# Relative logits stored head by head, and a reordered way from the second job to the heads, in a macaron block on eight cores

## The chip, the cores and the metric

The kernel runs on all 8 cores of one Trainium2 chip. Cores 0 to 3 lie on one die, 4 to 7 on the other. Each core has half of one of four sequences and works alone. The time of a run is that of its slowest core, in device microseconds; the kernel before takes 191.99 us (median of three runs, 191.76 to 192.21).

## What is computed

A macaron block: half a mixture-of-experts layer, attention with learned relative positions, and half the same layer again, all in float32. x is 4 sequences of 512 tokens of 128 columns.

```python
x = x + 0.5 * ffn(layernorm(x))
x = x + attn(layernorm(x))
x = x + 0.5 * ffn(layernorm(x))
# ffn: 8 experts (width 352), weights of the top 2 of a softmax over 8 gates, and a shared expert (width 192):
#   y = sum_e comb[:, e] * ((silu(x @ w1[e]) * (x @ w3[e])) @ w2[e]) + shared(x)
# attn: 16 heads of 8 columns
#   logits[h, i, j] = q[h, i] . k[h, j] / sqrt(8) + pos[h, i, j]
#   pos = (unscaled query) . rel_emb[h, j - i + 99] for |j - i| <= 99, and -1e8 outside
#   softmax over j, times v, times proj_w.T, plus bias
```

As far keys count for nothing, a core needs for its 256 tokens the keys of 256 + 100. The relative logits pair its queries with tokens of another place in the batch (the reference reshapes queries by length and batch), so a core also computes the queries of two further tiles, called afar.

## The kernel before

The tokens are tiles of 128: two of the core's own (0, 1), a halo tile of 100 (2) and two afar (3, 4). The feed-forward layer runs in three jobs: job 0 over afar and halo (356 columns), job 1 over the own tiles (256), and, after attention, job 2 over the own tiles. This document calls them job 1, job 2 and job 3 in that order. A job has 24 units of up to 128 hidden rows: per unit six matmuls of float32r (`up`, L983 to L987: high times high, low times high, high times low, for w1 and w3), the activation on ScalarE (L825), the product on VectorE (L697), the weighing with the expert's weight on GpSimd (L549), and the down matmul (L1020), five units later. Three units of each four experts join the last 96 rows of one expert with 32 rows of another; they need a copy of weight rows on ScalarE (`join`, L853).

One list of steps, `STEPS`, made by `all_steps()`, sets the order of work on every engine: each engine walks it and takes the steps that it has a part in, so moving a step in the list moves it in each engine's queue. Waits are semaphores written by hand.

Between the jobs and the heads stand:

- In the rounds of job 2, two *pieces* a round: PE multiplies the afar queries with the embeddings of two heads (L1071), ScalarE copies the 2 x 199 columns from PSUM to `rl` (`piece`, L901). `rl` is laid out [group of 4 heads, column, head in group], so one head's columns lie 16 bytes apart. SyncE writes each group of four heads to a scratch tensor in DRAM (L500, 128 runs of 3680 bytes), and reads back with a row step one shorter than written, which shifts each row by one column: the band (L511). A read covers 16 partitions; there are 8 for each tile of queries. The buffer `band` was w1 and w3 before; GpSimd fills it with -1e8 in nine clears, and what lies outside 16-row groups is that fill.
- After job 2: `drain` (ScalarE copies the sum out of PSUM), `back` (two transposes), `add`, statistics (`stat`, `variance`) on VectorE, `rsqrt` on GpSimd (L536), `scale` (L623), `turned` (two transposes and a copy), `proj` q and k (L1045), split into high and low (`hi` ScalarE L887, `lo` VectorE L714), `pick` (L1054, L1055: matmuls that bring heads into rows; q copied by ScalarE L893, k by VectorE L720), `v` (L1062, L726).
- The heads: 32 scores, n = 0 to 31, 16 for each tile of queries. `dot` (L1092) gives logits over 228 (tile 0) or 328 keys (tile 1); `score` (L740) on VectorE adds the band and takes the maximum of each row in one instruction; `low` subtracts, on VectorE for even n (L748) and on GpSimd for odd n (L570); `turn` (L1105) transposes in blocks of 128; `exp` on ScalarE (L908); `pv` (L1127). In group g of four heads the list holds the dots and scores of g, the turns of g - 1 and the products of g - 2. Near the end, tile 0's result is turned back, projected, normalised and flipped (L960) while tile 1's heads run.
- `warm` steps are transposes of the identity on PE (L948) into a bank that nobody reads. `function` steps are tiny activations on ScalarE (L831) that fetch a table: 1 the exponential's, 2 the sigmoid's.

The read of the band on VectorE and the steps behind job 2:

```python
skew[qt][:, h // 4, :, h % 4]
...
    steps += [("drain", 1), ("function", 1), ("warm", 3, DOT_BANK), ("back", 1), ("warm", 6, DOT_BANK)] + [("add", 1, t) for t in JOBS[1]]
```

## Time and profile before

| | before |
|---|---|
| time, median of 3 runs | 191.99 us |
| the profiled execution: its time | 192.32 us |
| its span (core 1, the slowest) | 190.5 us |
| spans of the eight cores | 185.7 to 190.5 us |
| busy: PE, VectorE, ScalarE, GpSimd | 165.6, 96.5, 94.6, 85.8 us |
| mean granted clock of the cores | 0.924 to 0.966 |

The rows further down are from one profiled execution. A matmul's end is modelled, and each runs on for some 0.17 us after the next may start, so the distance between starts tells PE's pace. "Idle before" is the time an engine stood before an instruction, and behind the arrow is who released it. PEclk is the granted clock of TensorE as a share of 2.4 GHz. PE is matmuls, DVE is VectorE, ACT is ScalarE, POOL is GpSimd, SP is SyncE.

### The profile page before, as it was taken

The page shows a single profiled execution, that of the slowest core. Times are in us where ns is not written, and L with a number is a line of the kernel's source. Part 1 is how long each engine was busy: PE and PEld are TensorE (multiplying, and loading weights), DVE is VectorE, ACT ScalarE, POOL GpSimd, SP SyncE. Part 2 cuts the span into 40 slices and gives each one's busy share as a digit, 9 for nine tenths or more (in the row PEclk, how much of TensorE's full clock was granted, in tenths as well). Part 3 has the DMA queues.
Part 4 walks back from the last instruction along what each step waited for, and adds up shares of the span by engine and source line. Part 5 has one row for each costly group of instructions (what it writes and reads, how often), then busy time and mean ns, then how long its engine had stood idle before and what let it go on. Part 6 is the DMA issues. An engine that isn't in the chain of part 4 may idle for free.

```text
span 190.5 us, 3337 instructions; the slowest of 8 cores (185.7 to 190.5 us)
## 1 busy us (share of the span) xinstructions
PE 165.6 (87%) x1090; PEld 136.7 (72%) x1090; DVE 96.5 (51%) x279; ACT 94.6 (50%) x221; POOL 85.8 (45%) x117
## 2 busy tenths in 40 slices
PE   0395999999999999999996869999649789999992
PEld 0293988888888799877985735556426579999981
DVE  1428544746998384122315596797481139223331
ACT  3246257577844355999722424345235315464430
POOL 3283387747899765434413022132130010766560
PEclk9999589999999999999999995557996999999998
DMA  5999940000000000065699999000000000000000
GB/s 103 249 298 327 325 156 3 0 3 0 0 5 0 0 0 3 16 281 230 265 143 133 130 131 129 5 0 3 0 0 3 0 2 0 5 0 0 3 2 28
DMA packets 7009, 14.20 MB, mean 75 GB/s; under 512 B 976, under 2 KB 3856, under 8 KB 6864
## 3 DMA queue, kind: packets, MB, share of 16 engines
q1 hardware_dynamic: 6704, 13.88, 30.0%
q8 instruction: 9, 0.15, 0.4%
q10 hardware_dynamic: 288, 0.11, 0.2%
q14 instruction: 8, 0.07, 0.2%
HBM read 10.09 MB, written 3.90 MB: 73 GB/s over the span
## 4 chain that ended last, share of the span: by engine, by line
PE 68%; DVE 8%; issue 8%; ACT 5%; DMA 4%; SPq 3%; POOL 2%; DVEq 0%; ACTq 0%; POOLq 0%
PE bank L1020 16%; PE bank L983 10%; PE bank L987 9%; PE bank L984 9%; PE bank L1105 7%; DMA band<-w_in 4%; PE bank L1002 4%; PE bank L1127 3%; PE bank L1092 2%; ACT rl L901 2%; DVE weight L740 1%; PE bank L1071 1%; PE bank L1054 1%; DVE sc L740 1%; PE bank L948 1%
## 5 line engine op out<-in xcount | busy, mean ns | idle before, releaser
L549 POOL TENSOR_TENSOR g<-g,weight 128x256 f32<-128x256 f32 (+1 forms) x66 | 53.7, 832 | 42.8 <-DVE g L697 17.6
L983 PE MATMUL bank<-xhi,w_hi 128*128 128x256 f32 (+1 forms) x144 | 56.4, 392 | 3.3 <-DVE g L697 2.3
L697 DVE TENSOR_TENSOR g<-th,bank 128x256 f32<-128x256 f32 (+1 forms) x66 | 29.5, 452 | 45.2 <-ACT th L825 42.7
L825 ACT ACTIVATE th<-bank 128x256 f32<-128x256 f32 (+1 forms) x72 | 29.8, 418 | 39.4 <-PE bank L987 37.8
L1020 PE MATMUL bank<-g,w 128*128 128x256 f32 (+1 forms) x144 | 47.5, 415 | 0.1
L987 PE MATMUL bank<-xlo,w_hi 128*128 128x256 f32 (+1 forms) x144 | 44.2, 307 | 0.0
L984 PE MATMUL bank<-xhi,w_lo 128*128 128x256 f32 (+1 forms) x144 | 44.1, 306 | 0.0
L983 PEld LDWEIGHTS bank<-xhi,w_hi 128*128 128x128 f32 x144 | 28.3, 197 | 8.3 <-DVE g L697 2.8
L984 PEld LDWEIGHTS bank<-xhi,w_lo 128*128 128x128 f32 x144 | 28.3, 197 | 3.3 <-issue 0.4
L987 PEld LDWEIGHTS bank<-xlo,w_hi 128*128 128x128 f32 x144 | 28.0, 194 | 0.1
L1020 PEld LDWEIGHTS bank<-g,w 128*128 128x128 f32 x144 | 22.7, 191 | 1.6 <-POOL g L549 0.8
L908 ACT ACTIVATE g<-bank 128x256 f32<-128x256 f32 (+1 forms) x32 | 13.4, 437 | 18.0 <-PE bank L1105 17.1
L536 POOL TENSOR_TENSOR rstd<-ve,mhalf 128x3 f32<-128x3 f32 (+2 forms) x6 | 4.2, 708 | 22.4 <-DVE ve L614 22.4
L740 DVE CUSTOM_DVE_ANT_0 weight<-bank,band 128x328 f32<-128x328 f32 x16 | 11.3, 747 | 5.5 <-PE bank L1092 5.5
L901 ACT COPY rl<-bank 128x398 f32<-128x398 f32 x16 | 12.8, 915 | 0.1
L570 POOL TENSOR_SCALAR weight<-weight,smax 128x328 f32<-128x328 f32 x8 | 4.9, 613 | 14.7 <-DVE smax L740 14.7
L960 PE MATMUL bank<-ident,xn 128*128 128x128 f32 x7 | 1.9, 351 | 10.7 <-DVE xn L623 10.6
L1127 PE MATMUL bank<-g,v 128*32 128x128 f32 (+1 forms) x160 | 11.0, 359 | 0.0
L1002 PE MATMUL bank<-ident,spread 128*128 128x128 f32 x56 | 10.7, 288 | 0.0
L948 PE MATMUL bank<-ident 128*128 128x128 f32 x77 | 10.6, 274 | 0.0
L570 POOL TENSOR_SCALAR sc<-sc,smax 128x228 f32<-128x228 f32 x8 | 3.8, 475 | 14.9 <-DVE smax L740 14.9
L799 ACT CAST w_hi<-band 128x384 fp32r<-128x384 f32 (+3 forms) x16 | 7.7, 507 | 4.7 <-DMA band<-w_in 4.6
(104 smaller groups left out, 226.3 us busy)
## 6 DMA issues: line engine op xcount, KB each, us to landing
rel_rows<-rl SPq DMA_DIRECT2D x8, 460.0 KB, 2.9
band<-rel_rows SPq DMA_DIRECT2D x9, 215.0 KB, 13.5
band<-w_in SPq DMA_DIRECT2D x10, 192.0 KB, 6.9
sc<-pick_in SPq DMA_DIRECT2D x1, 1024.0 KB, 11.7
w<-w_in SPq DMA_DIRECT2D x2, 384.0 KB, 8.2
band<-w_in SPq DMA_DIRECT2D x2, 256.0 KB, 7.7
w<-w_in SPq DMA_DIRECT2D x1, 512.0 KB, 9.7
band<-w_in SPq DMA_DIRECT2D x2, 224.0 KB, 8.8
```

The source lines that it names most:

```text
L549: nc.gpsimd.tensor_tensor(gc[0:m, at, 0:w], g[0:m, n % G_RING, 0:w], weight[0:m, UNITS[u][0][0], 0:w], ALU.mult).then_inc(s_gc, 1)
L697: nc.vector.tensor_tensor(to, th[0:m, n % TH_RING, 0:w], h3, ALU.mult).then_inc(s_g, 1)
L740: nc.vector.tensor_tensor_reduce(scored(n), bank[:, DOT_BANK + n % ROWS_OF_HEADS, 0:count], skew[qt][:, h // 4, :, h % 4], 1.0, -3e38, ALU ...
L825: nc.scalar.activation(th[0:m, n % TH_RING, 0:w], bank[0:m, b1, c1:c1 + w], ACT.Silu).then_inc(s_th, 1)
L901: nc.scalar.copy(*piece_move(m)).then_inc(s_rl, 1)
L908: nc.scalar.activation(pT[:, n % PT_RING, 0:w], bank[:, TURN_BANK + n % 2, 0:w], ACT.Exp, scale=-1.0).then_inc(s_pT, 1)
L983: mm(out, hi_w[:, cols], hi_x, start=True, stop=False)
L984: mm(out, lo_w[:, cols], hi_x, start=False, stop=False)
L987: ins = mm(out, hi_w[:, cols], lo_x, start=False, stop=True)
L1002: ins = nc.tensor.transpose(bank[:, b, i * P:(i + 1) * P], comb[:, i, e:e + 1].broadcast_to([P, P]), ident[:])
L1020: mm(bank[:, Y_BANK, 0:w], w2[0:m, u, :], hidden, start=(u == 0), stop=(u == NU - 1)).then_inc(s_y, 1)
L1127: ins = mm(bank[VW * row:VW * (row + 1), O_BANK[part], j * P:(j + 1) * P], v[0:m, kt, n % H, :], pT[0:m, n % PT_RING, kt * P:(kt + 1) * P] ...
```

## The change

1. The scratch rows of relative logits are laid out head by head, each with 128 columns of -1e8 on both sides. The padding is written by four DMAs early on, from a part of `band` that GpSimd fills at the start; the nine clears and the two fills of `rl` are gone. `rl` is [head, column] without padding, so piece copies write contiguous columns. The shift of one column a row is made in writing (step ROW + 1), and the band of a query tile is read by one DMA over 128 partitions. A score reads contiguous columns.
2. The norm of job 2's result goes tile by tile (norms 3 and 4; later norms move up by one).
3. k is projected and picked ahead of q. The values come after the first four dots and scores. The fill of tile 1's score buffer and `xb` move into the first head groups on GpSimd; the fill of tile 0's moves from round 30 to 24.
4. The last joined unit moves one place up, ahead of the last unit of expert 7, in all three jobs.
5. Warm steps: one instead of three transposes behind each of five down matmuls, others redistributed.
6. `function` 2 moves behind tile 1's turned heads.

```diff
-            UNITS += [[(e0 + i - 1, 2 * P, REST), (e0 + 3, 2 * P + (i - 1) * THIRD, THIRD)]]
+            UNITS.insert(len(UNITS) - (e0 + i == E - 1), [(e0 + i - 1, 2 * P, REST), (e0 + 3, 2 * P + (i - 1) * THIRD, THIRD)])
...
-GROUP = 16
-QL = GROUP
-QP = QL + NREL + QL - 1
+PAD = P
+QP = PAD + NREL + PAD
 ROW = H * QP
-QS = P * (ROW + 4)
+QS = P * (ROW + 1)
...
+            steps += {0: [("v", 1), ("warm", 8, COOL_BANK)], 1: [("fill", 1)], 2: [("xb",)]}.get(g, [])
...
-                steps += [("function", 2)] if n + 2 == QT * H else []
...
-    tail = [("oback", *KEEPS[2]), ("onorm", *KEEPS[2]), ("oturn", last), ("oturned", last), ("oproj", last), ("oadd", last),
+    tail = [("oback", *KEEPS[2]), ("onorm", *KEEPS[2]), ("oturn", last), ("oturned", last), ("function", 2), ("oproj", last), ("oadd", last),
...
     for i in range(2 * NU, 2 * NU + DOWN_LAG):
-        rounds[i].append(("warm", 3, DOT_BANK, 2 * NU - 3))
+        rounds[i].append(("warm", 1, DOT_BANK, 2 * NU - 3))
...
-    steps += [("drain", 1), ("function", 1), ("warm", 3, DOT_BANK), ("back", 1), ("warm", 6, DOT_BANK)] + [("add", 1, t) for t in JOBS[1]]
-    steps += [("stat", 3, t) for t in JOBS[1]] + [("variance", 3), ("warm", 6, DOT_BANK)] + [("rsqrt", 3), ("warm", 6, DOT_BANK)]
-    steps += [("scale", 3), ("warm", 2, DOT_BANK), ("turned", 1), ("warm", 4, DOT_BANK)]
-    steps += [("proj", "q"), ("proj", "k"), ("warm", 2, DOT_BANK)]
-    steps += [("pick", what, half) for half in range(2) for what in ("q", "k")] + [("v", 1), ("warm", 3, DOT_BANK)]
+    steps += [("drain", 1), ("function", 1), ("warm", 3, DOT_BANK), ("back", 1), ("warm", 8, DOT_BANK)]
+    for n, t in ((3, 0), (4, 1)):
+        steps += [("add", 1, t), ("stat", n, t), ("variance", n), ("rsqrt", n)]
+    steps += [("warm", 12, DOT_BANK), ("scale", 3), ("scale", 4), ("turned", 1), ("warm", 4, DOT_BANK), ("proj", "k"), ("proj", "q"), ("warm", 9, DOT_BANK)]
+    steps += [("pick", what, half) for half in range(2) for what in ("k", "q")]
...
-            return (rl[:, j, QL:QL + NREL, row:row + 2].rearrange("p w r -> p r w"),
+            return (rl[:, 4 * j + row:4 * j + row + 2, :],
...
+            sp.wait_ge(s_neg, 1)
+            for qt in range(QT):
+                for c0 in (0, PAD + NREL):
+                    dst = bass.AP(scratch.tensor, scratch.offset + qt * QS + c0, [[ROW + 1, P], [QP, H], [1, PAD]])
+                    sp.dma_start(dst, band[:, 2 * WUP:2 * WUP + H * PAD].rearrange("p (h w) -> p h w", h=H)).then_inc(s_pad, 16)
...
-                    dst = bass.AP(scratch.tensor, scratch.offset + qt * QS + j * 4 * QP, [[ROW + 4, P], [1, 4 * QP]])
-                    sp.dma_start(dst, rl[:, j].rearrange("p q r -> p (q r)")).then_inc(s_rw[qt][j], 16)
-            sp.wait_ge(s_neg, len(CLEAR_AT))
+                    dst = bass.AP(scratch.tensor, scratch.offset + qt * QS + 4 * j * QP + PAD, [[ROW + 1, P], [QP, 4], [1, NREL]])
+                    sp.dma_start(dst, rl[:, 4 * j:4 * j + 4, :]).then_inc(s_rw[qt][j], 16)
+            for done in s_wlo:
+                sp.wait_ge(done, len(PARTS))
+            sp.wait_ge(s_pad, 16 * 2 * QT)
             for qt in range(QT):
                 for written in s_rw[qt]:
                     sp.wait_ge(written, 16)
...
+                src = bass.AP(scratch.tensor, scratch.offset + qt * QS + PAD - 1 + WIN_AT[qt], [[ROW, P], [QP, H], [1, KEYS[qt][1]]])
+                sp.dma_start(skew[qt], src).then_inc(s_sk[qt], 16)
...
-                                               skew[qt][:, h // 4, :, h % 4], 1.0, -3e38, ALU.add, ALU.max,
+                                               skew[qt][:, h, :], 1.0, -3e38, ALU.add, ALU.max,
...
-                n = 2 + i
-                pe.wait_ge(s_xn, tiles_before(n + 1))
-                for a in range(len(NORMS[n])):
-                    ins = nc.tensor.transpose(bank[:, b, a * P:(a + 1) * P], xn[:, n % 2, a, :], ident[:])
+                tiles = [(2, a) for a in range(len(NORMS[2]))] if i == 0 else [(3, 0), (4, 0)]
+                for a, (n, at) in enumerate(tiles):
+                    pe.wait_ge(s_xn, tiles_before(n + 1))
+                    ins = nc.tensor.transpose(bank[:, b, a * P:(a + 1) * P], xn[:, n % 2, at, :], ident[:])
```

## Rows read from the trace of the kernel before

**Rows 1.** Cores: span in us, mean granted TensorE clock

```profile
core 1: 190.5 us, clock 0.924
...
core 3: 185.7 us, clock 0.966
```

**Rows 2.** Core 1 by stage: length, busy us (count), PEclk, DMA share, GB/s

```profile
78.00:92.00 14.00, 13.49 (x84) 11.26 (x83) 3.61 (x9) 13.85 (x26) 6.04 (x9) 1.00 0.53 208
99.00:110.00 11.00, 8.61 (x67) 7.44 (x66) 5.13 (x15) 4.28 (x8) 1.78 (x4) 1.00 1.04 135
110.00:114.00 4.00, 2.60 (x12) 1.58 (x12) 4.00 (x16) 0.76 (x3) 1.42 (x3) 0.98 1.08 135
114.00:131.00 17.00, 17.00 (x122) 9.94 (x120) 12.62 (x45) 7.32 (x19) 4.83 (x9) 0.50 0.31 40
131.00:141.00 10.00, 7.16 (x87) 5.05 (x83) 7.09 (x22) 4.26 (x10) 1.91 (x4) 1.00 0.00 0
```

**Rows 3.** Timeline, ScalarE: start, us, engine, line, operation, [idle before, releaser]

```profile
76.20 1.07 ACT L893 CAST q_afar<-bank 128x512 fp32r<-128x512 f32 x2 [0.46 <-PE bank L1055]
...
79.98 1.59 ACT L901 COPY rl<-bank 128x398 f32<-128x398 f32 x2
...
81.34 0.44 ACT L825 ACTIVATE th<-bank 128x256 f32<-128x256 f32 x1
...
81.66 1.60 ACT L901 COPY rl<-bank 128x398 f32<-128x398 f32 x2
```

**Rows 4.** Timeline, PE, piece products of two rounds

```profile
77.42 0.71 PE L1071 MATMUL bank<-relr,q_afar 128*128 128x400 f32 x2
...
78.92 0.74 PE L1071 MATMUL bank<-relr,q_afar 128*128 128x400 f32 x2
```

**Rows 5.** Timeline, PE, filling transposes and a down matmul of job 2

```profile
97.05 0.49 PE L948 MATMUL bank<-ident 128*128 128x128 f32 x3
97.38 0.60 PE L1020 MATMUL bank<-g,w 128*128 128x256 f32 x2
```

**Rows 6.** Timeline, VectorE, scaling of both tiles of the norm

```profile
102.24 1.13 DVE L623 TENSOR_SCALAR xn<-x,mv,rstd 128x128 f32<-128x128 f32 x2 [0.88 <-POOL rstd L536]
```

**Rows 7.** Timeline, VectorE, last pick of the keys and first score

```profile
108.62 0.69 DVE L720 TENSOR_SCALAR k<-bank 128x512 fp32r<-128x512 f32 x1 [0.26 <-PE bank L1055]
...
109.93 0.55 DVE L740 CUSTOM_DVE_ANT_0 sc<-bank,band 128x228 f32<-128x228 f32 x1 [0.28 <-PE bank L1092]
```

**Rows 8.** VectorE by line and shape: busy us, mean ns, idle, releaser

```profile
L697 DVE TENSOR_TENSOR g<-th,bank 128x256 f32<-128x256 f32 x44 | 18.2, 419 | 32.6 <-ACT th L825 32.5
...
L740 DVE CUSTOM_DVE_ANT_0 weight<-bank,band 128x328 f32<-128x328 f32 x16 | 11.3, 747 | 5.5 <-PE bank L1092 5.5
...
L697 DVE TENSOR_TENSOR g<-th,bank 128x356 f32<-128x356 f32 x22 | 11.3, 519 | 12.5 <-ACT th L825 10.2 <-POOL g L549 2.3
...
L740 DVE CUSTOM_DVE_ANT_0 sc<-bank,band 128x228 f32<-128x228 f32 x16 | 8.3, 559 | 2.0 <-PE bank L1092 1.9
```

**Rows 9.** Timeline: turned heads, flip of tile 0, table load

```profile
135.28 0.33 PE L1141 MATMUL bank<-ident,g 128*128 128x128 f32 x1 [1.84 <-DVE g L757]
...
143.31 0.30 PE L960 MATMUL bank<-ident,xn 128*128 128x128 f32 x1 [2.98 <-DVE xn L623]
...
147.13 1.28 ACT L831 ACT_TABLE_LOAD   x1
```

**Rows 10.** Timeline, GpSimd, the last weighing of job 3

```profile
184.64 0.72 POOL L549 TENSOR_TENSOR g<-g,weight 128x256 f32<-128x256 f32 x1 [0.92 <-DVE g L695]
```

**Rows 11.** Page part 2: what the DMA engines moved, in 40 slices

```profile
GB/s 103 249 298 327 325 156 3 0 3 0 0 5 0 0 0 3 16 281 230 265 143 133 130 131 129 5 0 3 0 0 3 0 2 0 5 0 0 3 2 28
```

**Rows 12.** Timeline, SyncE's queue: issues of the band reads

```profile
93.79 10.04 SPq L511 DMA_DIRECT2D band<-rel_rows  x16
```

**Rows 13.** Timeline, VectorE, first score of tile 1

```profile
122.98 0.74 DVE L740 CUSTOM_DVE_ANT_0 weight<-bank,band 128x328 f32<-128x328 f32 x1 [1.35 <-PE bank L1092]
```

**Rows 14.** Stages of core 3, columns as in rows 2

```profile
115.00:119.00 4.00, 4.00 (x50) 2.26 (x49) 3.97 (x18) 2.39 (x8) 1.44 (x3) 0.98 0.68 90
```

More of the change, by code:

```diff
@@ L99 @@
 GROUPS = QT * H // ROWS_OF_HEADS
-FILLS = sum((k0 > 0) + (k0 + count < KEY_TILES[qt] * P) for qt, (k0, count) in enumerate(KEYS))
-CLEAR_PARTS = 8
-CLEAR_AT = [(2 * WUP, BAND_AT[-1])] + [(2 * WUP * i // CLEAR_PARTS, 2 * WUP * (i + 1) // CLEAR_PARTS) for i in range(CLEAR_PARTS)]
+FILLS = [sum((k0 > 0) + (k0 + count < KEY_TILES[qt] * P) for qt, (k0, count) in enumerate(KEYS[:n + 1])) for n in range(QT)]
 VW = 32
@@ L228, in put @@
             rounds[i].append(kind)
-    put((0, ("clear", 0)), (5, ("stat", 1, 0)), (6, ("stat", 1, 1)), (7, ("variance", 1)), (10, ("rsqrt", 1)), (11, ("scale", 1)),
+    put((5, ("stat", 1, 0)), (6, ("stat", 1, 1)), (7, ("variance", 1)), (10, ("rsqrt", 1)), (11, ("scale", 1)),
         (12, ("flip", 1)), (12, ("flip_high", 1)), (13, ("flip_low", 1)), (13, ("whole", 1)),
         (16, ("relr", 0)), (18, ("relr", 1)), (20, ("relr", 2)), *[(21 + i, ("relr", 3 + i)) for i in range(4)],
-        *[(13 + 2 * i, ("pick_of", i)) for i in range(NJ + 1)], (30, ("pad",)))
-    spread_out([("clear", i + 1) for i in range(CLEAR_PARTS)], rounds, 20, 20 + 13)
+        *[(13 + 2 * i, ("pick_of", i)) for i in range(NJ + 1)], (24, ("fill", 0)))
     end = NU + DOWN_LAG
@@ L265 @@
 MISC_KINDS = ("flip", "gates", "spread", "back", "turned", "proj", "pick", "v", "piece")
-MISC = [step for step in in_order(*MISC_KINDS) if step != ("flip", 4)]
+MISC = [step for step in in_order(*MISC_KINDS) if step != ("flip", 5)]
 COMBS, JOINS, PROJS, PICKS, ADDS = (in_order(kind) for kind in ("spread", "join", "proj", "pick", "add"))
@@ L342, in build_program @@
         w1 = band[:, 0:WUP]; w3 = band[:, WUP:2 * WUP]
[L343 removed]
+        skew = [band[:, BAND_AT[qt]:BAND_AT[qt + 1]].rearrange("p (h w) -> p h w", h=H) for qt in range(QT)]
         small = sb("small", [P, SMALL_AT[-1]])
@@ L1074, in left_by_misc @@
             def left_by_misc(b):
-                held = [step for step in MISC[:MISC.index(("flip", 5))] if misc_bank(*step) == b]
+                held = [step for step in MISC[:MISC.index(("flip", 6))] if misc_bank(*step) == b]
                 left_bank(pe, held[-1])
```

81 lines of the change are left out of this document (29 added, 52 removed).

## Prediction

> **What bounds the kernel now.** First the spans of the cores [rows 1]: core 1 is the profiled one; core 3 is 4.8 us shorter at a higher mean clock, so part of the time is a matter of TensorE's clock. Then busy time by stage of core 1 [rows 2]. From 78 to 92 us ScalarE is busy 13.85 of 14 us: it copies the sixteen pieces of relative logits, and it sets the pace, not PE. From 99 to 110 no engine is full: that is the chain from the second job's result over norm, projection and pick to the first score. From 110 to 114 VectorE is full (4.00 of 4) with scores and PE is not (2.60). From 114 to 131 PE is full at clock 0.50, the lower of its two levels (1.2 GHz, not 2.4). From 131 to 141 the clock is back at 1.00 and neither is full: they wait for each other. So the time before the heads is a chain, and the heads are bound by PE while its clock is low and by VectorE while it is high.
>
> **Pieces.** A piece copy writes rl today with a step of 16 bytes. Two of them hold ScalarE from 79.98 to 81.34, so 0.68 us each, and with one activation a round is 1.68 us (79.98 to 81.66). A contiguous cast of 512 columns has two in 1.07 us, 0.48 from start to start [rows 3]; for 398 columns I count 0.39. A ScalarE round would then be 1.1 us, and PE is late next: while ScalarE was not yet behind, a round with two pieces took PE 1.50 us (77.42 to 78.92) [rows 4]. The stage holds eight rounds, at 1.50 us 12.0 in place of ScalarE's 13.9: **-1.9**. If the step costs nothing, 0; more than 1.9 it can't be, since PE stands behind it.
>
> **Filling transposes at the end of job 2.** Ten fewer lie between its last down matmuls; three take 0.33 us (97.05 to 97.38) [rows 5]: **-1.1**. GpSimd's last weighing must not be late for that; the reordered units put the joined one ahead of it, so it comes earlier (priced under End).
>
> **Norm by tile.** Today one rsqrt for both tiles is followed by two scalings, 1.13 us, slowed to 0.57 each beside GpSimd's xb, which moves away [rows 6]. After the change the first tile's rsqrt runs under the second's statistics. The second rsqrt comes some 0.4 us later (its statistics now stand behind the first tile's), and behind it is one unslowed scaling and one transpose in place of two of each: 1.13 + 0.14 - 0.35 - 0.4, **-0.6** (bounds 0 and -0.8; a loss would take more than 0.9 of new waits). The twenty filling transposes of this stretch stay twenty and end ahead of the scaling.
>
> **Keys first, values late.** Today VectorE takes the keys' second half at 108.62, then adds the value bias, and the first score starts at 109.93 [rows 7]; in PE's queue the value matmuls and three transposes stand before the first logits. With keys first VectorE takes half 0 at once, half 1 is free 0.6 us earlier, and the score follows directly: **-1.2** (0.6 to 1.3). The values and eight transposes now stand in PE's queue between logits 3 and 4, some 1.6 us; whoever waits for that is score 4. They lie beside the four scores before it; if the scores get faster as below, **+0.6** of it shows. The nine transposes behind the projection end when lo is ready: 0 to +0.2. GpSimd's fill and xb, moved between its subtractions in the heads, meet an engine busy 4.83 of 17 us [rows 2]: 0, and what waits for them comes four groups later.
>
> **The scores.** A score over 328 columns takes 747 ns, over 228 559: 1.9 ns a column. The product of the feed-forward jobs (also PSUM with SBUF, float32) takes 519 ns for 356 columns and 419 for 256: 1.0 a column [rows 8]. The score reads the band with a step of 16 bytes, the product all operands without one. I take 1.0 ns for the contiguous score, as the strided ScalarE copy too pays 0.29 us over 398 columns [rows 3]. Bounds: 0.9 ns a column and nothing, so 0.2 us less over 228 and 0.3 over 328, or 0. VectorE's sum falls by 16 x 0.2 + 16 x 0.3 = 8 us, but that is not the gain: while PE is full at clock 0.50 it is worth nothing. It counts where PE stands behind scores. At the start, the transposes follow four scores: **-0.6**. Later PE waits 1.84 us for tile 0's normalised heads and 2.98 for its normalised rows, both queued on VectorE behind four scores and two subtractions [rows 9]. With four scores 1.2 us shorter the first wait loses 1.1, the second 1.6 (its chain also starts from an earlier logit), and logits that wait for a free bank another 1.0 to 2.0 of the ten us from 131 to 141, in which PE is idle 2.84 [rows 2]: **-4.4**. What is late next is PE itself.
>
> The Trainium skill speaks for it in kind: "Advanced Engine Details and Errata", section SBUF Cachelines, says that a read which changes its 16-byte line at every element is penalised. Against it stands "Vector Engine (DVE) Microarchitecture Reference", section 7: a fused form halves its rate when both sources are float32 in SBUF, as no port is left for the accumulator; here one source is in PSUM. By a rule of that kind the score stays as it is, which is rival 2.
>
> **Table fetch.** The load of 1.28 us at 147.13 stands ahead of the copy of heads on ScalarE [rows 9], and PE waits for that copy; most of the load but not all of it shows, as PE has matmuls left when it starts: I take **-0.8** (0 to -1.3). In its new place the next ScalarE step comes over 2 us later, behind projection, norm and scaling; without that cover it would cost 1.3.
>
> **End.** The last weighing starts 184.64 after 0.92 us of idle [rows 10], as it waits for the joined copy; in the new order it is free earlier, but down matmuls still stand ahead: **-0.25** (0 to -0.6).
>
> **DMA.** The scratch rows get 128 columns of padding on each side, which four DMAs of 1 MB write. They lie where the queue moves next to nothing, from 33 to 76 us [rows 11]: 0, unless they run under 100 GB/s. GpSimd's clears fall away in the same stretch; nothing waits for them there: 0. The piece writes become 512 runs of 796 bytes (407 KB), one for each PE round, and may take 1.9 us each before a piece of tile 1 has to wait for the tile it overwrites. The sixteen reads, each into 16 partitions, keep the DMA engines full [rows 2] at 130 GB/s from 95 to 119 us. They become two reads into 128 partitions, 1.87 MB in runs of 912 bytes and 2.69 MB in runs of 1312. The weights, also over 128 partitions in runs of mostly 1.5 KB, came at 325 [rows 11]. Bounds: 130 and 325 GB/s. Today the first is issued at 93.79 [rows 12]; with the pieces 1.9 us earlier and the last write in front, data can start at 91.5 to 92, so with 1.5 us for the landing the first is there at 99 to 107, needed at 105, and the second at 107 to 128, needed at 118 (the first score of tile 1 starts at 122.98 [rows 13], less the 4.8 gained ahead of it). I take 250, nearer to the weights because all partitions are written: 100 and 111, in time: 0.
>
> The Trainium skill, "SBUF — State Buffer", section "Door 1", gives 104 GB/s into partitions 0 to 15 and 328 into all 128; the trace is within a quarter of both. By it alone the reads land in time.
>
> **Sum.** -1.9 - 1.1 - 0.6 - 1.2 + 0.6 - 0.6 - 4.4 - 0.8 - 0.25 = -10.2; I take 0.4 off for new waits: -9.8. The profiled execution took 192.3 us (span 190.5), 0.3 above the median of 192.0: **182.5**.
>
> **Rivals.** (1) *The clock holds.* The clock falls just after the thin stretch around 110 and stays low for 17 us on core 1, on core 3 it is back at 0.98 from 115 on [rows 2, 14]. The change puts matmuls and transposes into that stretch, and faster scores leave less of a hole. At 1.00 the 17 us of PE work are 8.5, with the exponentials between them 11: another -6, **176.5**. Against it: it has to hold on all eight cores, PE full with transposes and small matmuls did not bring it back for 17 us, and ten transposes are taken out elsewhere. (2) *The change doesn't do what it says for VectorE*: the rate is that of the reduction, not of the step. The start and the -4.4 are gone, nothing shows of the values either, the sum is -5.9 + 0.4: **187** (about 182 if the clock holds too). For it: no other group here has an accumulator. (3) *The band lands late, slower than before.* Place: VectorE's first score of tile 1. At 130 GB/s the second read lands at 128, 10 us after it is needed: 192. That is the deciding point; at 100 it lands at 139, 21 late, of which some 5 come back as PE then has less at low clock: **198**. For it: four times the runs, a third of the size, all cores at once. Against it: 325 for the weights. (4) *Mildly late*, at 150 to 200 GB/s: 2 to 6 us, **185 to 189**.
>
> **How the numbers follow.** Forecast 0.38, clock 0.25, own rate 0.17, mildly late 0.10, slower 0.08, other waits that leave nothing 0.02. The likeliest is 182.5. The range runs from 175.5, just below the clock's case, to 190, above own rate and mild lateness; about a tenth lies on either side. A measurement here tells 0.2% (0.4 us) from nothing. Faster 0.90, within 0.02, slower 0.08.
>
> **What would show it.** Right: piece copies near 0.5 us and PE rounds of 1.50 there; scores near 0.4 and 0.35 us; the first score near 105; less than 2 us of idle ahead of tile 0's flip; no table load ahead of the copy of heads; both reads landed ahead of the first score of their tile; and the granted clock from 108 on tells forecast from rival 1. Wrong: scores still at 0.75 and 0.56, a first score that waits for DMA, piece copies with gaps, or a new idle stretch of PE before the projection.

## The result, and the profile after

The changed kernel takes **199.95 us** (median of 4 runs, 198.34 to 201.12) against 192.1 us for the kernel before beside it: ratio 1.039, 95% interval 1.028 to 1.050. It is slower; 182.5 was forecast, and the time lies outside the range. Times in this document are medians of all executions of a kernel, while ratios and intervals leave out slow ones, those in which one die ran longer at a lower clock than the other or that were over 1.5% above the fastest.

Four cores of the changed kernel, span and mean granted clock (answers to [rows 1]):

```profile
core 0: 195.4 us, clock 0.936
core 1: 190.2 us, clock 0.946
core 2: 197.9 us, clock 0.939
core 3: 191.8 us, clock 0.933
```

The other four have spans of 194.6 to 195.1 us. Every core is slow, so the loss is not that of one core, and the clocks (0.928 to 0.947) are near those of before (0.924 to 0.966). Page part 2 of core 2, 40 slices of 4.95 us (answers to [rows 11]):

```profile
PEclk9999999999999999995899999755899699999999
DMA  4999999999999996999999998910000000000000
GB/s 104 249 287 314 329 229 75 82 76 79 79 71 78 79 73 49 127 106 102 109 95 88 89 288 220 306 68 0 3 0 0 3 2 0 3 2 0 3 0 27
```

The queue that moved next to nothing from 33 to 76 us is now busy nearly all the time up to 125 us. Up to 30 us it loads weights at up to 329 GB/s; then it writes padding at 71 to 82 GB/s, then pieces at 88 to 127, and only the reads of the band are quick again (220 to 306). SyncE's queue of core 2 (start, time until all are issued; answers to [rows 12]):

```profile
15.90 40.17 SPq L494 DMA_DIRECT2D rel_rows<-band  x4
78.66 26.89 SPq L499 DMA_DIRECT2D rel_rows<-rl  x8
105.81 12.37 SPq L507 DMA_DIRECT2D band<-rel_rows  x2
```

ScalarE's piece copies (timeline, columns as in [rows 3]):

```profile
77.75 0.88 ACT L877 COPY rl<-bank 128x398 f32<-128x398 f32 x2
78.97 0.89 ACT L877 COPY rl<-bank 128x398 f32<-128x398 f32 x2
...
91.92 0.88 ACT L877 COPY rl<-bank 128x398 f32<-128x398 f32 x2 [8.17 <-DMA rel_rows<-rl]
95.98 0.88 ACT L877 COPY rl<-bank 128x398 f32<-128x398 f32 x2 [2.53 <-DMA rel_rows<-rl]
99.59 0.88 ACT L877 COPY rl<-bank 128x398 f32<-128x398 f32 x2 [2.44 <-DMA rel_rows<-rl]
104.28 0.89 ACT L877 COPY rl<-bank 128x398 f32<-128x398 f32 x2 [3.08 <-DMA rel_rows<-rl]
```

The copies themselves are as cheap as forecast (two in 0.88 us). But from tile 1 on each group of four heads (two pairs, one line above) waits until the write of tile 0's piece has left `rl`: 16.2 us in all on this core (10.3 to 21.9 over the eight, mean 15.6). The activations of the second job stand behind them in ScalarE's queue, so the job ends late. Then VectorE, last pick of the keys and first score (answers to [rows 7]):

```profile
118.68 0.69 DVE L697 TENSOR_SCALAR k<-bank 128x512 fp32r<-128x512 f32 x1 [0.59 <-PE bank L1031]
122.62 0.40 DVE L717 CUSTOM_DVE_ANT_0 sc<-bank,band 128x228 f32<-128x228 f32 x1 [3.24 <-DMA band<-rel_rows]
```

Groups by line and shape (answers to [rows 8]):

```profile
L717 DVE CUSTOM_DVE_ANT_0 weight<-bank,band 128x328 f32<-128x328 f32 x16 | 7.3, 496 | 7.0 <-PE bank L1068 7.0
L877 ACT COPY rl<-bank 128x398 f32<-128x398 f32 x16 | 7.1, 495 | 16.6 <-DMA rel_rows<-rl 16.2 <-PE bank L1047 0.3
L717 DVE CUSTOM_DVE_ANT_0 sc<-bank,band 128x228 f32<-128x228 f32 x16 | 5.6, 390 | 5.6 <-DMA band<-rel_rows 3.2 <-PE bank L1068 2.4
```

Where the time went, from VectorE's timeline of each core, as means over the eight cores. The last product of job 2 is the last L697 of before and its counterpart. Each further column is the stretch from the event of the column ahead of it to its own; the first of them, to the first score, is called the chain here, the next two the heads:

| kernel | last product of job 2 ends | to first score | to first score of tile 1 | to end of last score | to end of span |
|---|---|---|---|---|---|
| before | 94.7 | 14.3 | 12.7 | 16.9 | 49.7 |
| changed | 105.8 | 16.3 | 10.9 | 13.1 | 48.3 |

All but the first part and 3.9 us of waiting for the band (mean of the eight waits ahead of the first score) got shorter: chain 16.3 - 3.9 = 12.4 for 14.3, heads 24.0 for 29.6, the rest 48.3 for 49.7. That is 8.9 us gained, and 11.1 + 3.9 = 15.0 lost: +6.1, against +6.0 between the mean spans (188.4 and 194.4). Both losses are waits for transfers. A second loss goes with a late band: on cores 0 and 4, whose first score waited 0.4 us or less for it, the clock held and tile 0's heads took 8.8 us; on the six that waited 3.2 to 7.2 us the clock was down in them, and they took 10.7 to 12.4 (no run takes the two apart).

### The profile page after: what moved, and what is told of

Same layout as the page of the kernel before. It is cut to its first block, busy times and chain, and to the rows that moved or that the text cites. A ratio compares the mean times of both kernels' runs of the same rounds, so it can differ in the third digit from the quotient of the medians.

```text
span 197.9 us, 3315 instructions; the slowest of 8 cores (190.2 to 197.9 us)
## 1 busy us (share of the span) xinstructions
PE 165.5 (84%) x1092; PEld 137.7 (70%) x1092; DVE 87.1 (44%) x280; ACT 90.2 (46%) x221; POOL 79.9 (40%) x108
## 4 chain that ended last, share of the span: by engine, by line
PE 61%; DMA 24%; DVE 6%; SPq 3%; issue 2%; ACT 2%; POOL 1%; DVEq 0%; ACTq 0%
PE bank L996 16%; DMA rel_rows<-rl 11%; PE bank L959 9%; DMA band<-rel_rows 8%; PE bank L960 8%; PE bank L963 8%; PE bank L1081 6%; DMA band<-w_in 4%; PE bank L1103 4%; PE bank L978 3%; PE bank L1068 2%; SPq L481 1%; DVE weight L717 1%; ACT rl L877 1%; SPq L482 1%
## 5 line engine op out<-in xcount | busy, mean ns | idle before, releaser
L996 PE MATMUL bank<-g,w 128*128 128x256 f32 (+1 forms) x144 | 46.8, 413 | 0.0
L960 PE MATMUL bank<-xhi,w_lo 128*128 128x256 f32 (+1 forms) x144 | 44.9, 312 | 0.0
L963 PEld LDWEIGHTS bank<-xlo,w_hi 128*128 128x128 f32 x144 | 28.8, 200 | 0.1
L884 ACT ACTIVATE g<-bank 128x256 f32<-128x256 f32 (+1 forms) x32 | 13.1, 437 | 17.9 <-PE bank L1081 17.3
L1047 PE MATMUL bank<-relr,q_afar 128*128 128x400 f32 x16 | 6.7, 485 | 10.1 <-ACT rl L877 10.1
L877 ACT COPY rl<-bank 128x398 f32<-128x398 f32 x16 | 7.1, 495 | 16.6 <-DMA rel_rows<-rl 16.2
L533 POOL TENSOR_TENSOR rstd<-ve,mhalf 128x1 f32<-128x1 f32 (+2 forms) x7 | 4.7, 672 | 21.0 <-DVE ve L591 21.0
L528 POOL TENSOR_TENSOR w_lo<-band,w_hi 128x384 fp32r<-128x384 f32 (+3 forms) x8 | 8.9, 1112 | 6.6 <-ACT w_hi L776 6.6
L1047 PEld LDWEIGHTS bank<-relr,q_afar 128*128 128x128 f32 x16 | 3.4, 210 | 11.7 <-ACT rl L877 11.2
L924 PE MATMUL bank<-ident 128*128 128x128 f32 x79 | 10.9, 274 | 0.0
L1103 PE MATMUL bank<-g,v 128*32 128x128 f32 (+1 forms) x160 | 10.4, 344 | 0.0
L717 DVE CUSTOM_DVE_ANT_0 weight<-bank,band 128x328 f32<-128x328 f32 x16 | 7.3, 496 | 7.0 <-PE bank L1068 7.0
L978 PE MATMUL bank<-ident,spread 128*128 128x128 f32 x56 | 10.4, 280 | 0.0
## 6 DMA issues: line engine op xcount, KB each, us to landing
sc<-pick_in SPq DMA_DIRECT2D x1, 1024.0 KB, 12.7
```

Of the source, the lines that this page charges most:

```text
L884: nc.scalar.activation(pT[:, n % PT_RING, 0:w], bank[:, TURN_BANK + n % 2, 0:w], ACT.Exp, scale=-1.0).then_inc(s_pT, 1)
L924: nc.tensor.transpose(bank[:, b, 0:P], ident[:], ident[:])
L960: mm(out, lo_w[:, cols], hi_x, start=False, stop=False)
L963: ins = mm(out, hi_w[:, cols], lo_x, start=False, stop=True)
L978: ins = nc.tensor.transpose(bank[:, b, i * P:(i + 1) * P], comb[:, i, e:e + 1].broadcast_to([P, P]), ident[:])
L996: mm(bank[:, Y_BANK, 0:w], w2[0:m, u, :], hidden, start=(u == 0), stop=(u == NU - 1)).then_inc(s_y, 1)
```

## The experiments

The theory at first (A): each written run costs some 105 ns of a DMA engine, whatever it carries. In the padding, 512-byte runs at 78 GB/s over 16 engines give 512 x 16 / 78 = 105 ns. Rivals: the bytes set the time (B); the piece writes are slow only because the padding stands in front of them (C); the addresses cost, since rows are shifted against each other by one column, so that runs start at any multiple of 4 bytes (D). The letters of later runs are those of their own expectations.

**Padding in long runs.**

```diff
-                for c0 in (0, PAD + NREL):
-                    dst = bass.AP(scratch.tensor, scratch.offset + qt * QS + c0, [[ROW + 1, P], [QP, H], [1, PAD]])
+                dst = bass.AP(scratch.tensor, scratch.offset + qt * QS, [[ROW + 1, P], [ROW // 4, 4], [1, ROW // 4]])
...
+            sp.wait_ge(s_pad, 16 * QT)
```

> The padding is written as whole rows in long runs (1024 runs of 7280 bytes, 7.5 MB) in place of 8192 runs of 512 bytes (4.2 MB), and the pieces wait for its end. In the changed kernel the 8192 runs take from about 29 to 78 us, some 100 ns for each run of one of the 16 queues' engines, at 75 to 80 GB/s. Theory A (each written run costs about 100 to 125 ns whatever it carries up to some size): the padding is over in 16 to 26 us, by 55 us, although it carries 1.8 times the bytes; ScalarE's wait of 8.2 us before the first piece of tile 1 goes, the waits of 2.5 to 3 us before the next three stay (a piece write of 512 runs of 796 bytes still takes about 4 us); time 190 to 195. Rival B (writes to the scratch are bounded by bytes, at 78 GB/s): padding takes 95 us, the first piece waits until 125 us, time over 225. Rival C (a piece write is slow only because the padding is in front of it): no waits at the pieces at all, 182 to 187.

196.88 us (ratio 1.024, 1.016 to 1.033). 7.5 MB went at 233 to 241 GB/s and were over by 59 us: bytes (B) are out. ScalarE's waits at the pieces fell from 16.2 to 8.5 us (core 2 in both) but stayed, and the wait for the band ahead of the first score grew (mean 6.7 us, 3.9 in the changed kernel), so the backlog (C) is worth 3 us and no more. The time is above A's range too.

**Padding in runs of 1024 bytes.** The right padding of a head and the left one of the next as one run.

```diff
+                dst = bass.AP(scratch.tensor, scratch.offset + qt * QS + PAD + NREL, [[ROW + 1, P], [QP, H - 1], [1, 2 * PAD]])
```

> The right padding of one head and the left padding of the next, which lie side by side, are written as one run of 1024 bytes: 3840 runs of 1024 bytes and 512 of 512 bytes, 4.2 MB as before. Theory A (100 to 125 ns for each run): padding takes 27 to 34 us, at about 150 GB/s, over by 65 us; the wait of 8.2 us before the first piece of tile 1 goes or shrinks under 3, the later ones of 2.5 to 3 us stay; time 190 to 196. Rival B (bytes bound it): as in the changed kernel, over at 78 us, 198 to 202.

197.0 us (1.025, 1.017 to 1.034). 116 to 125 GB/s in place of 78. Time for a run of one engine at shifted addresses: 105 ns for 512 bytes, 16 x 1024 / 119 = 138 for 1024, 16 x 7280 / 238 = 489 for 7280, close to 75 ns and 0.057 ns a byte. A cost for each run, as A has it, is still in agreement, but not A's size: it had about 150 GB/s and 190 to 196 us. Nor does it say what the 75 ns are.

**The same runs at multiples of 512 bytes.** Rows not shifted (the skew is left out, so the band holds other values), slots of 384 columns. The pieces also wait for the end of the padding, which here comes long before them.

```diff
-QP = PAD + NREL + PAD
+QP = 3 * PAD
-QS = P * (ROW + 1)
+QS = P * ROW
...
-                    dst = bass.AP(scratch.tensor, scratch.offset + qt * QS + c0, [[ROW + 1, P], [QP, H], [1, PAD]])
+                    dst = bass.AP(scratch.tensor, scratch.offset + qt * QS + c0, [[ROW, P], [QP, H], [1, PAD]])
```

> Every run in the scratch starts at a multiple of 512 bytes: rows are not shifted against each other and a head's slot is 384 columns; the count and the sizes of the runs written stay (8192 of 512 bytes, 8 times 512 of 796 bytes). The skew is left out, so the band read holds other values. Theory A (a cost for each run): padding still takes until 75 to 80 us at 75 to 85 GB/s, and the time is 197 to 203. Rival D (the runs are slow since they start at odd 4-byte addresses and so touch a partly written line at either end): the padding runs at 200 GB/s or more and is over by 50 us, the waits before the pieces of tile 1 fall from 16 us in all to under 4, time 182 to 188.

**185.02 us** (0.956, 0.947 to 0.965) with the same number and sizes of runs. Page part 2, slices of 4.6 us:

```profile
GB/s 96 217 296 304 336 343 306 294 249 1 0 5 0 0 0 0 7 203 173 172 127 131 300 282 300 28 0 4 0 0 4 0 2 4 2 0 0 4 0 29
```

The padding goes with the weights at about 300 and is over by 42 us. Theory A falls, D stands: the addresses cost, not the count. The waits at the pieces are 3.5 us on this core; the piece runs, 796 bytes from aligned starts, still take 9.2 us to land.

**How large is the unit?** Five extra writes of 1024 runs of 512 bytes, rows shifted by 512, 64, 32, 16, 4 bytes.

```diff
+            for i, (n, to) in enumerate(zip((128, 16, 8, 4, 1), probes)):
+                dst = bass.AP(to.tensor, to.offset, [[8 * PAD + n, P], [PAD, 8], [1, PAD]])
```

> As the run with the skew on the read side, with five more writes of 1024 runs of 512 bytes (0.5 MB each) into memory that nothing reads, one after the other, each waited for, between the padding and the pieces; rows shifted against each other by 512, 64, 32, 16 and 4 bytes. Theory A (partly written lines cost): 512 and 64 bytes land alike, in 3 to 4 us; 4 bytes in 8 to 9 us, from 100 to 107 ns a run in the changed kernel; 32 and 16 bytes in between or like 4 bytes, which tells the size of the line. Rival B (only multiples of 512 bytes are fast): 64 bytes is already as slow as 4.

DMA issues (count, KB each, us from issue to landing), shifts from 512 down to 4 bytes:

```profile
probe_line<-band SPq DMA_DIRECT2D x1, 512.0 KB, 2.9
probe_sixtyfour<-band SPq DMA_DIRECT2D x1, 512.0 KB, 2.9
probe_thirtytwo<-band SPq DMA_DIRECT2D x1, 512.0 KB, 3.0
probe_sixteen<-band SPq DMA_DIRECT2D x1, 512.0 KB, 4.8
probe_four<-band SPq DMA_DIRECT2D x1, 512.0 KB, 6.8
```

Shifts by multiples of **32 bytes** are free. At 4 bytes the same writes take 3.9 us more, 3.9 / 64 runs an engine = 61 ns a run; 8 to 9 us were expected. At 16 bytes, half the rows start at a multiple of 32, and half of that is paid (1.9). The other cores agree: 2.7 to 3.0 us for the first three, 4.1 to 5.0 at 16 bytes, 6.5 to 8.0 at 4. The Trainium skill names such a unit for another kind of transfer: "Collectives: The Full Stack", section Rules for kernel authors, wants buffers 32-byte aligned, as that keeps the hardware from reading, changing and writing back. The probe agrees in its 32 bytes; what the engine does with a partly written unit no run here shows.

**Skew on the read side.** The full computation again: rows are written at equal addresses and read back with a step one shorter. Slots of 384 columns share their padding.

```diff
+QP = 3 * PAD
+ROW = H * QP + PAD
+QS = P * ROW
...
-                    dst = bass.AP(scratch.tensor, scratch.offset + qt * QS + 4 * j * QP + PAD, [[ROW + 1, P], [QP, 4], [1, NREL]])
+                    dst = bass.AP(scratch.tensor, scratch.offset + qt * QS + 4 * j * QP + PAD, [[ROW, P], [QP, 4], [1, NREL]])
...
-                src = bass.AP(scratch.tensor, scratch.offset + qt * QS + PAD - 1 + WIN_AT[qt], [[ROW, P], [QP, H], [1, KEYS[qt][1]]])
+                src = bass.AP(scratch.tensor, scratch.offset + qt * QS + PAD - 1 + WIN_AT[qt], [[ROW - 1, P], [QP, H], [1, KEYS[qt][1]]])
```

> The skew of one column a row is moved from the writes to the reads: rows of the scratch lie 6272 columns apart and are read back 6271 apart, a head's slot is 384 columns, its piece starts at a multiple of 512 bytes, and the padding to its right is shared with the padding to the left of the next (4096 runs of 1024 bytes and 256 of 512, 4.3 MB, all at multiples of 512 bytes), written before the pieces. The output is the full one. Theory A (writes that start off a boundary cost; the run without shift had its padding done by about 45 us and the time 185.0): padding over by 50 us, pieces wait under 5 us in all, first score near 107 to 108, time 183 to 187. Rival B (what cost was that the two sides of the transfer, row step and read step, differ, so that reads now pay): reads at under 150 GB/s throughout, first score after 112, time 190 or more.

187.1 us (0.977, 0.971 to 0.983); reads that start at any multiple of 4 bytes go at 284 to 316 GB/s, where in the run without shift, with all starts at multiples of 512, they went at 282 to 300. But pieces ran at 112 to 186 GB/s, and VectorE waited 0.7 to 3.8 us ahead of its first score. One thing about the addresses was left: a run of 796 bytes ends inside a unit.

**First read earlier.** Tile 0's read ahead of the last piece write of tile 1.

```diff
+EARLY_AT = 3
...
+                    if (qt, j) == (1, EARLY_AT):
...
+                        read(0)
                     sp.wait_ge(s_rl, qt * PAIRS + 2 * j + 2)
```

> As the run with the skew on the read side, and the band read of tile 0 is issued before the last of the four piece writes of tile 1 in place of behind it. Theory A (the first score waits for a read that queues behind tile 1's writes): VectorE's wait of 0.2 to 2.9 us ahead of its first score goes, first score 0.5 to 2.5 us earlier after the end of the second job, time 0 to 2 us under that run. Rival B (the read of tile 0 then holds the writes and the read of tile 1 up): a wait of some us ahead of the first score of tile 1, time the same or longer.

186.81 us (0.976, 0.966 to 0.985), the same. First scores came 2 us earlier after job 2, but tile 1's first then waited 4.2 to 6.7 us for the other read: B, a wait put in the place of the one removed.

**Whole units.** One more column a head, set to -1e8 once.

```diff
-                    dst = bass.AP(scratch.tensor, scratch.offset + qt * QS + 4 * j * QP + PAD, [[ROW, P], [QP, 4], [1, NREL]])
+                    dst = bass.AP(scratch.tensor, scratch.offset + qt * QS + 4 * j * QP + PAD, [[ROW, P], [QP, 4], [1, RW]])
...
+                    nc.gpsimd.memset(rl[:, :, NREL:RW], NEG).then_inc(s_edge, 1)
```

> As the run with the skew on the read side, with the piece runs 800 bytes long in place of 796 (one column of padding behind each head, kept in the on-chip tile), so that they end as well as start at a multiple of 32 bytes; in the probe, runs that start and end there went at about the rate of those at multiples of 512. Theory A (only partly written units of 32 bytes cost): the piece writes, which still ran at 112 to 186 GB/s, run at 250 or more; ScalarE's wait of 3 us at the pieces of tile 1 falls under 1, VectorE's wait of 0.7 to 3.8 us ahead of its first score under 1.5; time 184 to 186 against 187.1. Rival B (short runs of 800 bytes are slow by themselves, whole or not): rate and waits as in that run, 186.5 to 187.5.

178.85 us, and on a repeat:

> The best version once more, for its interval. 178 to 179.5 us, ratio to the kernel before 0.93.

**178.19 us, ratio 0.927 (0.921 to 0.933): 7.3% less than before**, and 10.9% less than the changed kernel. Piece writes from issue to landing, first with 796 bytes, then with 800:

```profile
rel_rows<-rl SPq DMA_DIRECT2D x8, 398.0 KB, 8.9
```

```profile
rel_rows<-rl SPq DMA_DIRECT2D x8, 400.0 KB, 3.3
```

Four bytes more a run, and the transfers are off the path: no piece and no score waits for them on any core (landing 6.2 to 11.4 us over the cores with 796 bytes, 3.0 to 3.7 with 800). The gain is more than theory A had (184 to 186), since something else came with it: the clock, below. This kernel is called the best version from here on. With the early read on top:

> The run with runs of 800 bytes, and the band read of tile 0 issued ahead of the last piece write of tile 1. With slower writes this moved the wait from the first score (gone) to the first score of tile 1 (5.9 us) and gave nothing. Theory A (the two reads, 15 us together, have to be over in time, and that is set by when the last piece write lands): with faster writes both waits are under 1 us, time 182 to 185. Rival B (the read of tile 0 holds the last write up all the same): 2 us or more ahead of the first score of tile 1, time that of the run without it or longer.

178.93 us (0.935, 0.927 to 0.942): nothing gained, and A's range (182 to 185) missed as its starting point was. No first score waits, but neither did one without it; and on cores 5 and 7 tile 1's first score now waits 1.3 and 2.4 us for its read, as B has it. Core 7 is the slowest of that execution.

**Padding kept on chip, with the shift on either side.** Head by head, but with the 16-column padding, runs of 3680 bytes and 16 reads of 16 partitions of before; shifted writes first, then shifted reads. The edit of the second against the first:

```diff
-                    dst = bass.AP(scratch.tensor, scratch.offset + qt * QS + 4 * j * QP, [[ROW + 1, P], [1, 4 * QP]])
+                    dst = bass.AP(scratch.tensor, scratch.offset + qt * QS + 4 * j * QP, [[ROW, P], [1, 4 * QP]])
...
-                    src = bass.AP(scratch.tensor, scratch.offset + qt * QS + GROUP * a * (ROW + 1) + QL - 1 + c0 - GROUP * a,
-                                  [[ROW, GROUP], [QP, H], [1, width]])
+                    src = bass.AP(scratch.tensor, scratch.offset + qt * QS + GROUP * a * ROW + QL - 1 + c0 - GROUP * a,
+                                  [[ROW - 1, GROUP], [QP, H], [1, width]])
```

> The changed kernel with logits head by head, but the padding (15 or 16 columns on either side) kept in the on-chip tile and written with the pieces as one run of 3680 bytes for each partition and 4 heads, at rows shifted by 4 bytes, and the band read back in 8 reads a tile, 16 partitions each, over a cleared region, as before the change. Theory A (number of written runs is what cost): piece writes land in about 3 us, no long wait at the pieces of tile 1, the last unit of the second job ends at 94 to 96 us, the first score at 105 to 107; time 180 to 185, which is faster than before by 4 to 6 percent. Rival D (a shift by 4 bytes is what is slow): the piece writes take over 6 us still, time 188 or more. Rival E (the heads give the gain back because the clock falls to half): the chain is as short, but the heads take as long as before, 185 to 188.

> The version with padding in the on-chip tile (runs of 3680 bytes, 8 reads of 16 partitions a tile), with the skew moved from the writes to the reads, so that each written run starts and ends at a multiple of 32 bytes; nothing else is changed against it. Theory A (the shift of 4 bytes is what slowed its piece writes to 5.5 us from issue to landing, against 2.9 where the rows were shifted by 16 bytes): back to 3 us or less, VectorE's wait ahead of its first score, 1.6 to 2.5 us, under 1; time 184.5 to 186 against 186.5. Rival B (the shift matters only in short runs): landing 5 us or more still, time 186 to 187.

186.54 and 186.64 us. The writes land in 5.5 us shifted by 4 bytes (between A's 3 and D's 6; 2.9 before the change, shifted by 16), in 2.6 with none (A of the second run; its 184.5 to 186 us missed). The medians are alike, though the lowest executions are 185.2 and 183.7, so a gain of a microsecond is not ruled out. The first score came 1.6 us sooner after job 2 (12.5 for 14.1, mean of the cores), and then tile 1's first score waited 2.4 to 6.2 us for the reads into 16 partitions, which take runs of 860 bytes at 111 to 130 GB/s. VectorE's waits on one core of the second version, from 100 to 140 us (us in total, times, longest):

```profile
DVE weight L734 <- DMA band<-rel_rows: 6.2, 1, 6.2
```

**The parts by themselves.** First only the short chain, with the layout and transfers of before; then only the layout, with the transfers of the best version.

> The kernel before with only the shorter way from the second job to the heads (unit order, norm tile by tile, keys first, values late, table fetches moved, waiting multiplies), with the logits of four heads interleaved, the padding in the on-chip tile and the 16 reads of before. Theory A (both parts of the change give time by themselves and only the transfers took it): from the last unit to the first score 12 us in place of 14.3, heads of tile 1 still 16.9 us, time 2 to 4 us under before: 187.5 to 190. Rival B (the chain part gives nothing, since the clock falls anyway and takes it back in the heads): 191 to 192.

> The kernel before, its order of steps from the second job to the heads unchanged, with only the layout of the best version so far (logits head by head, runs of 800 bytes at multiples of 32 bytes, skew on the read side, one read a tile). The best version has 178.9 us and the short chain alone gave 2.6 us (189.0 against 191.6). Theory A (the two parts add): 180.5 to 182.5. Rival B (the layout alone does nearly all of it, since with fast heads the chain is made up elsewhere): 178.5 to 180. Rival C (the clock held at full speed in the best version only with both): 183 to 187, with a granted clock of 0.94 to 0.96 in place of 0.98 to 1.00.

189.0 us (0.988, 0.981 to 0.995) and 183.92 us (0.956, 0.948 to 0.964). The chain gives 2.6, the layout 7.6, both 13.3: 3.1 more than the sum, C in part. Most of that is a matter of the slowest core. By mean spans (188.4 before, then 185.0, 177.9 and 173.8) the gains are 3.4, 10.5 and 14.6, only 0.7 more than the sum. But in the layout run, where most cores need 8.6 us from first score to tile 1, core 3 needs 11.1 and core 6 12.5, with a fallen clock, and the slowest core is the time.

**Why the clock holds.** Two runs: the best version with the logits interleaved (its transfers then go in whole runs of 3200 bytes and more), and the best version without the 8 waiting transposes of the first group.

```diff
-                                               skew[qt][:, h, :], 1.0, -3e38, ALU.add, ALU.max,
+                                               skew[qt][:, h // 4, :, h % 4], 1.0, -3e38, ALU.add, ALU.max,
...
-            steps += {0: [("v", 1), ("warm", 8, COOL_BANK)], 1: [("fill", 1)], 2: [("xb",)]}.get(g, [])
+            steps += {0: [("v", 1)], 1: [("fill", 1)], 2: [("xb",)]}.get(g, [])
```

> The best version with the logits of four heads interleaved as before the change, so that ScalarE writes and VectorE reads every fourth column; its transfers are in runs of 3200 bytes and more, whole and at multiples of 32 bytes. Theory A (the score takes 0.55 and 0.75 us in place of 0.39 and 0.50, and nothing else): heads of tile 1 16 to 17 us in place of 12.9, tile 0 1 to 2 us longer, pieces 0.9 in place of 0.5 us each, granted clock at 0.98 or more, 183 to 185.5. Rival B (the slower VectorE also makes the clock fall): clock at 0.94 to 0.96, tile 0 12.5 us or more in place of 8.8, 186 to 190.

> The best version (800-byte runs, skew on the read side) without the 8 waiting multiplies behind the first four heads. Theory A (the clock holds in the heads because VectorE no longer keeps TensorE waiting and no read is late): the clock stays at full speed, 178 to 179.5. Rival B (it holds because of these 8): it falls to half at 104 to 110 us for 3.5 us or more, 181 to 185.

188.52 us (0.982, 0.974 to 0.990) and 182.64 us. The second has no interval, but its six executions, 181.4 to 184.6 us, all lie above the best version's six (176.2 to 179.5), and in each of them some core has a mean clock of 0.939 to 0.943, where no core of the best version's six is under 0.968. In the profiled one cores 1, 2 and 7 kept their clock and need 8.8 us for tile 0, the others 10.0 to 12.2. Stages of core 0 of that run (PEclk, DMA share and GB/s are the last three):

```profile
103.00:106.00 3.00, 2.72 (x19) 1.91 (x18) 2.38 (x11) 1.08 (x2) 0.47 (x1) 1.00 1.01 311
106.00:108.00 2.00, 1.74 (x13) 1.14 (x12) 2.00 (x12) 1.01 (x4) 0.96 (x2) 0.94 0.96 318
108.00:120.00 12.00, 12.00 (x89) 6.75 (x89) 6.32 (x32) 4.92 (x14) 4.70 (x10) 0.50 0.07 26
```

Core 1 of the same run, whose clock held:

```profile
106.00:108.00 2.00, 1.75 (x14) 1.16 (x12) 1.92 (x13) 1.32 (x4) 1.11 (x4) 1.00 0.70 227
108.00:110.00 2.00, 2.00 (x28) 1.10 (x27) 1.45 (x9) 1.32 (x4) 1.42 (x5) 1.00 0.02 7
```

The stages of core 0 above, on core 3 of the best version:

```profile
103.00:106.00 3.00, 2.75 (x22) 2.02 (x20) 3.00 (x19) 0.66 (x2) 1.35 (x3) 1.00 0.87 277
106.00:108.00 2.00, 2.00 (x21) 1.25 (x21) 1.92 (x13) 1.32 (x4) 1.42 (x5) 1.00 0.05 20
108.00:120.00 12.00, 10.82 (x127) 6.64 (x126) 9.91 (x46) 6.40 (x17) 5.79 (x11) 1.00 0.01 1
```

On core 0 PE was busy 1.74 of 2 us from 106 to 108, and from 108 the clock was 0.50 (the lower level, 1.2 GHz). In the best version PE was busy throughout there, the clock stayed, and PE did 127 matmuls in 12 us for 89. But the busy time alone doesn't tell which core falls: core 1 was busy 1.75 of 2 us and kept its clock, and counted from its first score PE does the same work on all eight cores of that run. So in this kernel the 8 transposes are shown to keep the clock on every core; why without them it falls on five and not on three stays open.

With interleaved logits it fell on core 6 and held on core 2, after stretches that again differ little:

```profile
110.00:112.00 2.00, 1.59 (x10) 0.86 (x8) 2.00 (x10) 1.25 (x4) 0.53 (x2) 0.94 0.72 292
...
108.00:110.00 2.00, 1.69 (x10) 0.85 (x8) 2.00 (x10) 1.32 (x4) 0.48 (x1) 1.00 0.12 42
```

Core 2 needs 10.4 and 16.1 us for the two tiles against 8.8 and 12.9: the strided score costs 4.8 us with the clock held, and the fallen clock another 3.0 on core 6's tile 0 (13.4). Five cores went as rival B says (13.4 us for tile 0), three as A (10.4). Both the quick score and the 8 transposes are needed for all eight cores: the score without the transposes keeps three (six in the run with the layout alone), the transposes without the score three.

Means over the cores, columns as above (the time of before is that of its runs beside these experiments):

| kernel | time | job 2 | first score | tile 0 | tile 1 | rest |
|---|---|---|---|---|---|---|
| before | 191.6 | 94.7 | 14.3 | 12.7 | 16.9 | 49.7 |
| changed | 199.95 | 105.8 | 16.3 | 10.9 | 13.1 | 48.3 |
| read skew, 796 bytes | 187.1 | 92.8 | 14.7 | 11.1 | 13.9 | 48.3 |
| best, 800 bytes | 178.2 | 91.3 | 12.4 | 8.8 | 12.9 | 48.3 |
| best, interleaved | 188.5 | 93.5 | 12.4 | 12.3 | 16.9 | 48.2 |
| best, without the 8 | 182.6 | 91.5 | 12.4 | 10.3 | 13.6 | 48.2 |
| chain alone | 189.0 | 94.3 | 12.4 | 13.0 | 17.0 | 48.2 |
| layout alone | 183.9 | 91.7 | 14.3 | 9.4 | 12.9 | 49.6 |

## Why the prediction was wrong

**The step that failed is "DMA: 0".** It put the new writes to DRAM at nothing, with no row of such a write (short runs, rows shifted by 4 bytes) behind it, and asked of the piece writes what they may take (1.9 us) and not what they would. On the padding it set its condition, "unless they run under 100 GB/s", and gave that no weight: they run at 78. The pieces take 3.2 to 4.6 us each (407 KB at 88 to 127 GB/s). So the padding holds the queue to 78 us, and behind it the pieces hold ScalarE: 11.1 us at the end of job 2, and 3.9 us more ahead of the first score, where 0 was taken. What both lacked is the change's own line `ROW + 1`: before it, rows were shifted by 16 bytes in runs of 3680; after it, by 4 bytes in runs of 512 and 796. The run without shift shows it, 15 us less with the same number and sizes of runs, and the probe shows the unit. Two signs that the prediction names for being wrong came true, piece copies with gaps and a first score that waits for DMA.

**Rival 3 had the sign and the size (198) but not the mechanism.** Its place was tile 1's first score and its price a slow read; the reads were quick (220 to 306, 250 was taken), and that score waited for no DMA. What was late were writes, at ScalarE's copies of tile 1's pieces, ahead of everything that the rivals looked at. It had 0.08; a bound for short writes of its own would have earned more.

**The other terms, measured in the best version, where no transfer is in the way.** Pieces: -1.9 forecast. From the first piece copy to the last product of job 2 it takes 17.35 us before (17.32 with the chain alone) and 15.45 in the best version (15.51 with the layout alone): -1.9. PE's rounds with two pieces start 1.50 us apart, as in [rows 4]. (The last product itself ends 3.4 earlier, 94.7 to 91.3. The other 1.5 lies ahead of the pieces, where the cores of one run differ by more, and has no cause shown.) The three terms of the chain: -1.1 - 0.6 - 1.2 = -2.9 forecast, -1.9 measured (14.3 to 12.4; the chain alone gives the same). Filling transposes: -0.96, from the last product to `back` (3.97 to 3.01 us). Norm by tile: -0.48, from `back` to the second transpose of `turned` (4.08 to 3.60); the prediction's own terms, 1.13 + 0.14 - 0.35 - 0.4, add up to 0.5, not to the 0.6 that it wrote. **Keys first was mis-sized**: -0.46 in all, under its bounds of 0.6 to 1.3. The first score follows the last key pick sooner (0.23 us behind it, not 0.63), but that pick ends only 0.06 us sooner: the two picks start 0.95 us apart before (107.67 and 108.62 on core 1) and 1.31 on core 3 of the best version (100.47 and 101.78), where the second waits 0.61 us for PE. Scores: 390 and 496 ns, against 0.35 and 0.4 forecast, 1.06 ns a column between them; rival 2 is out. Table fetch and end: -1.05, measured -1.4 (49.7 to 48.3, not told apart). PE's waits for tile 0's heads and rows, 1.84 and 2.98 in [rows 9], are 0.74 and 1.95 in the changed kernel (-1.1 and -1.0, where -1.1 and -1.6 were taken).

The heads were **mis-sized**: -0.6 + 0.6 - 4.4 = -4.4 forecast. In the changed kernel they are 5.6 shorter, with the clock down on six cores; in the best version 7.9, as it holds. That is rival 1 (176.5, given 0.25): with clean transfers it is nearer to what comes (178.2) than the forecast of 182.5, and it needs the transposes in the first group, as its text supposed.

## What to carry to other kernels

Before a layout change, list for every DMA that writes DRAM the start and end address of each run modulo 32 bytes, for all rows; when rows have to be skewed against each other, put the odd step into the read, which costs nothing here, and pad the run to whole units (800 for 796 bytes: 8.9 us, part of it because the clock then held). Take the bound for a write from a row of a write with such addresses, or none. And follow a slow write to whoever reuses its source: here it held ScalarE, not the reader of the data.

## What was not expected of the hardware

- Written runs in DRAM that start or end inside a 32-byte unit: 61 ns more a run of 512 bytes and engine (6.8 against 2.9 us for 1024 runs), half of that at shifts of 16 bytes. Rates at shifts of 4 bytes: 78 GB/s for 512 bytes, 119 for 1024, 238 for 7280. The Trainium skill, "DMA: Bandwidth & Descriptors", section Specifications, gives 512 bytes as the least transfer for full rate; the trace agrees for runs at multiples of 32 bytes (about 300 GB/s beside the weights) and not for these, and there the measurement decides.
- Reads in runs of 912 and 1312 bytes at any multiple of 4 bytes went at 220 to 316 GB/s, those from multiples of 512 bytes at 282 to 300.
- Reads into 16 partitions stay at 111 to 133 GB/s with runs of 860 bytes as of four times that, and one read over 128 partitions with runs of 912 bytes went at 220 GB/s and more: at nearly the same length of runs, the number of partitions and the size of one DMA (0.2 against 1.9 MB) differ.
- The granted clock fell in the first heads on all cores before, and on none in the best version. There it fell on five cores only around the end of the scores (core 7: 0.50 from 131 to 134 us, after 0.61 us of PE work in the 2 us ahead). Those five need 48.6 to 48.9 us from the last score to the end, the three others 47.5 to 47.6.
